# Moving the group-number load behind the first weighting of rows, and the rescale of the sums behind the second

### What does this kernel compute?

```python
def gat_conv(x, src, dst, W, a_src, a_dst, b):
    H, C = a_src.shape
    h = (x @ W).reshape(-1, H, C)
    alpha_s = jnp.einsum('nhc,hc->nh', h, a_src)
    alpha_d = jnp.einsum('nhc,hc->nh', h, a_dst)
    e = jax.nn.leaky_relu(alpha_s[src] + alpha_d[dst], NEG_SLOPE)
    m = jax.ops.segment_max(e, dst, num_segments=N)
    ex = jnp.exp(e - m[dst])
    s = jax.ops.segment_sum(ex, dst, num_segments=N)
    alpha = ex / (s[dst] + 1e-16)
    out = jax.ops.segment_sum(h[src] * alpha[:, :, None], dst, num_segments=N)
    return out.reshape(-1, H * C) + b
...
h = jnp.maximum(_layernorm(x, axis=-1), 0.0)
x = x + _L0_gnn_ref(h, ...)   # two gat_conv
...
x = x + _L3_gnn_ref(h, ...)   # e times the edge weight, relu at the end
```

### Which lines change?

The load of the 16 group numbers moves from the start of VectorE's step to behind `rows0`. The rescale of the sums, with its wait for `factor`, moves from ahead of `rows0` to behind `rows1`, directly ahead of `add0`. The list of named steps is reordered to match. No operation is added or removed.

```diff
-        V = (["rescale", "rows0"] + scored + ["rows1", "add0", "add1", "add2", "add3", "col1", "carried", "carry",
+        V = (["rows0"] + scored + ["rows1", "rescale", "add0", "add1", "add2", "add3", "col1", "carried", "carry",
...
-                        gs = None
-                        if sums:
-                            _, gs = nc.values_load_multi_w_load_instructions(
-                                od["gof"][0:1, bass.ds(a.n * STEP, STEP)], engines=[ENG.DVE], min_val=0, max_val=NB,
-                                skip_runtime_bounds_check_because="the table is clamped to NB on the chip")
-
                         def add(*us):
...
                         if sums:
-                            done("factor", a)
-                            to = acc2[:, :, bass.ds(gs[0], 1), 0:W].rearrange("p a o (h f) -> p (a o) h f", h=H)
-                            v.did("rescale", eng.tensor_tensor(to, to, factor[:, :, :, :].to_broadcast([P, 2, H, CW]),
-                                                               ALU.mult))
                             eng.wait_ge(act, s.at("alphas", a))
-                        else:
-                            v.skip("rescale")
                         weigh_rows(0)
+                        gs = None
+                        if sums:
+                            _, gs = nc.values_load_multi_w_load_instructions(
+                                od["gof"][0:1, bass.ds(a.n * STEP, STEP)], engines=[ENG.DVE], min_val=0, max_val=NB,
+                                skip_runtime_bounds_check_because="the table is clamped to NB on the chip")
                         if scores:
...
                         weigh_rows(1)
+                        if sums:
+                            done("factor", a)
+                            to = acc2[:, :, bass.ds(gs[0], 1), 0:W].rearrange("p a o (h f) -> p (a o) h f", h=H)
+                            v.did("rescale", eng.tensor_tensor(to, to, factor[:, :, :, :].to_broadcast([P, 2, H, CW]),
+                                                               ALU.mult))
+                        else:
+                            v.skip("rescale")
                         add(0, 1, 2, 3)
```

### Where does the old version spend its time?

How to read it: one execution, slowest core, us unless ns; L and a number is a source line. 1 busy time by engine, 2 the same in 40 slices (tenths; PEclk the granted TensorE clock), 3 DMA queues, 4 the chain that set the end, 5 groups by cost and what they waited for, 6 DMA issues and landing times. The chain is left out here.

```text
span 8374.2 us, 130883 instructions
## 1 busy us (share of the span) xinstructions
PE 5232.4 (62%) x21517; PEld 3770.8 (45%) x21518; DVE 5899.1 (70%) x16005; ACT 3418.0 (41%) x7806; POOL 4766.9 (57%) x5092
## 2 busy tenths in 40 slices
PE   1455541357777467777456777774888885467775
PEld 1344440145555245555344555553666664244443
DVE  4877774467777667777578888886555556577777
ACT  0122220057777167777134444442222221266664
POOL 0477772077777077776055555551777774277774
PEclk8555555578888578888878888887888887588777
DMA  4233331245555145555065555562444443255553
GB/s 153 77 105 102 102 103 40 62 127 135 135 134 132 30 130 134 135 136 122 12 193 167 164 166 168 165 170 61 110 111 111 111 112 70 65 137 135 135 135 94
DMA packets 608540, 981.03 MB, mean 117 GB/s; under 512 B 315833, under 2 KB 370550, under 8 KB 608026
## 3 DMA queue, kind: packets, MB, share of 16 engines
q0 software_dynamic: 248160, 655.67, 29.5%
q1 hardware_dynamic: 359898, 299.06, 12.6%
q10 hardware_dynamic: 416, 25.60, 0.9%
HBM read 945.69 MB, written 60.94 MB: 120 GB/s over the span
## 5 line engine op out<-in xcount | busy, mean ns | idle before, releaser
L1488 POOL DMA_INDIRECT ad_ring<-tab_qv,ad_idx x816 | 774.7, 949 | 945.2 <-PE ad_po L1690 285.1
L458 POOL DMA_INDIRECT recs_s<-plc_recr,plc_posu x784 | 774.4, 988 | 528.1 <-DVE plc_ohl L405 289.4
L1028 POOL DMA_INDIRECT at_ring<-tab_s,at_idx x816 | 780.8, 957 | 467.1 <-DVE acc L1041 215.1
L1028 POOL DMA_INDIRECT at_ring_0b<-tab_s,at_idx_0b x816 | 784.2, 961 | 455.8 <-issue 206.4
L1028 POOL DMA_INDIRECT at_ring_0a<-tab_s,at_idx_0a x816 | 785.0, 962 | 445.8 <-issue 206.4
L1836 POOL DMA_INDIRECT ae_ring<-tab_a,ae_idx x816 | 798.0, 978 | 353.8 <-issue 178.8
L438 PE MATMUL plc_got<-plc_base_sb,plc_lot 128*128 128x25 f32 x1568 | 488.0, 399 | 501.9 <-DVE plc_ohh L406 301.0
L438 PEld LDWEIGHTS plc_got<-plc_base_sb,plc_lot 128*128 128x128 f32 x1568 | 393.1, 311 | 593.8 <-issue 312.1
L1188 PE MATMUL at_po<-at_rows,at_hot 128*128 128x260 f32 x1632 | 556.0, 499 | 109.5 <-DVE at_begin L101 80.6
L1674 PE MATMUL ad_pk<-node_a,ad_hr 128*128 x1632 | 462.9, 433 | 236.2 <-DVE ad_prod L1547 138.3
L1188 PE MATMUL at_po_0b<-at_rows_0b,at_hot_0b 128*128 128x264 f32 x1632 | 507.8, 464 | 114.7 <-DVE at_begin_0b L101 100.7
(11 more groups left out here) (495 smaller groups left out, 13428.8 us busy)
## 6 DMA issues: line engine op xcount, KB each, us to landing
plc_krow<-keyrow_f SPq DMA_DIRECT2D x98, 512.0 KB
plc_lrow<-lorow_f SPq DMA_DIRECT2D x98, 512.0 KB
at_rr_0a<-relrow_d SPq DMA_DIRECT2D x102, 256.0 KB
at_rr_0b<-relrow_d SPq DMA_DIRECT2D x102, 256.0 KB
ad_rr<-relrow_d SPq DMA_DIRECT2D x102, 256.0 KB
ae_feat<-attr_pad SPq DMA_DIRECT2D x816, 32.0 KB
at_rr<-relrow_s SPq DMA_DIRECT2D x102, 256.0 KB
attr_pad<-in_edge_attr_dram ACTq DMA_DIRECT2D x1, 25000.0 KB
```

The lines of the kernel that those rows point to most:

```text
L458: eng.indirect_dma_start(out=order["s"]["recs"], out_offset=bass.IndirectOffsetOnAxis(ap=posu[:, k:k + 1], axis=0), in_=recr[:, k, :], in_ ...
L1028: eng.indirect_dma_start(out=ring[:, t.slot * STEP + u, :], out_offset=None, in_=table, in_offset=bass.IndirectOffsetOnAxis(ap=idx[:, t.sl ...
L1488: eng.indirect_dma_start(out=ring[:, t.slot * STEP + u, :], out_offset=None, in_=table, in_offset=bass.IndirectOffsetOnAxis(ap=idx[:, t.sl ...
```

### How fast was the old version?

| | |
|---|---|
| time, median of 3 runs | 8390.69 us (8373.0 to 8395.02) |
| profiled execution, its own time | 8376.16 us |
| its span | 8374.2 us, mean granted TensorE clock 0.748 |
| TensorE busy | 5232.4 us (62%) |
| VectorE busy | 5899.1 us (70%) |
| ScalarE busy | 3418.0 us (41%) |
| GpSimd busy | 4766.9 us (57%) |
| first fused pass (0a): gathers of the ring | 785.0 us busy, mean 962 ns, 206.4 us idle as "issue" |

### What happened to the run time?

New time over old: 1.0106, so slower.

| | before | after |
|---|---|---|
| median | 8385.91 us (10 runs) | 8477.33 us (9 runs, 8447.78 to 8497.94) |
| ratio of the times | | 1.0106, 95% interval 1.0091 to 1.0121 |
| profiled execution, its own time | 8376.16 us | 8465.42 us |
| its span | 8374.2 us | 8463.4 us |
| VectorE busy | 5899.1 us | 5907.2 us |

The kernel became 91 us slower. VectorE has 8 us more of busy time, so the loss is waiting.

The account below looks back on a forecast made before the run. The loop was taken as bound by VectorE's work from y to exp, then the ScalarE and TensorE chain to y. Two passes at 33 us and the last at up to 10, taken as +68, gave 8459 us, range 8415 to 8500.

Parts of the forecast that it names:

- VectorE has slack before y: Just before y in the first fused pass, VectorE idles about 2.0 us a turn waiting for transposed scores, 97.2 us in all.
- Moving the load gains nothing: Ahead of y: first weighting of rows comes about 1.9 us earlier, the wait before y grows by as much.
- The rescale lengthens y to exp: Moving the rescale puts 0.71 us between y and exp, partly absorbed; about 0.65 us a turn in the first two passes.
- Every turn of these passes loses 0.65 us, 33 us a pass: Each of the first two passes loses about 0.65 us a turn, 33 us for 51 turns.
- The last pass loses 0 to 0.2 us a turn: Last pass: additions already wait 0.8 us a turn for TensorE, so it loses 0 to 0.2, up to 10 us.
- The sum: Three fused attention passes together: +66 to +76 us, less a little where gathers pace early turns; +68 taken.

### Why was the prediction right in the time and wrong in a step?

The prediction said 8459 us with a range of 8415 to 8500; the median is 8477.33 us, 91 us above the kernel before, where 68 were forecast.

Two marks divide a turn of the loop. y is the VectorE step that starts the running maxima as soon as TensorE has transposed the scores; exp is ScalarE's exponential. Of the three changed passes of 51 turns, the first and the second are the layers of the first GAT, and the last is the last layer.

**The main cause.** The rescale of the sums, about 0.7 us of VectorE, left a place where VectorE waits anyway and came to stand between y and exp, in a chain that closes the loop from turn to turn. With the rescale alone moved the kernel took 8446.64 us, ratio 1.0087 (1.0055 to 1.0120) to the kernel before. With the first weighting of rows first, then the load and the rescale, all still ahead of y, it took 8376.63 us, ratio 0.9994 (0.9984 to 1.0004). And a second operation of the rescale's size cost nothing in the old place (8370.59 us, ratio 0.9979), but 334 us more in the new one (8811.61 against 8477.33 us).

**VectorE has slack before y: right.** It waited there 97.2 us in 1000 us of the first pass before, and 180.6 us after. With load and rescale behind the first weighting, which then came earlier, exp to y took 6.97 us in the second pass, as before: y waits for the exponential of the turn before and what follows from it, and not for the first weighting.

**Moving the load gains nothing: right.** With load and rescale behind the first weighting and ahead of y, the wait before y grew from 97.2 to 146.3 us in the first pass, and the time stayed.

**The rescale lengthens y to exp: right in kind and nearly in size.** 0.65 us were forecast for the first two passes. In their ordinary turns, those with under 9 us at 1.2 GHz, this part took 13.49 us before and 14.07 us after in the first, 0.58 us more, and 0.65 us more in the second. Over all 49 turns that were counted it is 0.87 and 0.72 us more.

**Every turn of these passes loses 0.65 us, 33 us a pass: this step failed.** It took the other part of the loop, exp to y, as fixed. In ordinary turns that part became 0.69 us shorter, 6.99 to 6.30 us, so that such a turn did not lengthen at all: 20.47 us before, 20.37 after. The six matmuls in it that join the table scores took 1.65 us at a granted clock of 0.50, which is 1.2 GHz, and in an ordinary turn after the change 0.97 us with 0.91 as the mean of the stretch, most of it at 2.4 GHz. What lengthened were other turns: 24 of 49 in the first pass and 11 in the second, against 0 and 2 before, with a mean of 22.2 us. 24 turns of 22.26 us and 25 of 20.37 us make 1043.5 us, against 1003.2 us for 49 turns before, and that is the first pass's 40 us.

Half of these 24 turns lose their time ahead of exp, and half behind it. In 12 of them the clock fell to 1.2 GHz in the wait ahead of the third group of reducing matmuls: in the one shown the group took 3.69 us instead of 2.04, VectorE's additions wait for it, and y to exp took 15.32 us in the mean. In the other 12 y to exp was ordinary, 13.99 us. The end of the fourth group ran at 1.2 GHz, 3.02 us instead of 2.04, and TensorE transposed the exponential 1.46 us after its start instead of 0.56; exp to y took 8.12 us. In both kinds the joining matmuls were back at 1.65 us.

Ahead of the fall in the turn shown, TensorE had waited 1.96 us for VectorE. Waits of 2.0 us at the same point of the kernel before did not end in a fall in any of the 49 turns of the first pass, so the wait alone doesn't decide it.

The Trainium skill, "TensorE: Matmul & The Clock Gate", section "HAM oscillation — how this bites in real kernels", describes a loop whose matmuls come in short bursts, and whose long DMA waits between them throttle TensorE again, so that each burst starts at the low rate. The trace agrees in part: the group behind the wait shown started at 1.2 GHz and took 3.69 us. But this happened in 12 of 49 turns, and the waits here are for VectorE and about 2 us long, where those of the section's example last about 3 to 5 us.

**The last pass loses 0 to 0.2 us a turn: right.** Its 49 turns took 1002.9 us against 999.7. There additions had waited 23.1 and 16.4 us for TensorE before the change, and 8.2 and 8.4 us after.

**The sum came near in part by luck.** The three passes lost 61 us, where 68 were forecast. But the first lost 41 us and the second 15, where 33 were forecast for each, and the median moved by 91 us.

**How far the clock carries the cost: read from the traces, not shown by a run.** With 8 unused matmuls a turn, placed where TensorE waits, the kernel before took 8375.71 us and the changed one 8421.09 us, 45 us apart instead of 91, and the long turns fell from 24 to 5 in the first pass and from 11 to 8 in the second. That speaks for the clock. But in the profiled executions of these two kernels the three passes lost 55 us, hardly less than the 61 without the extra matmuls, and the second pass lost 28 us instead of 15. So the long turns account for the first pass's loss as it was profiled, and no run shows that the loss goes when they go. The rise with the size of the delay is steep: 0.7 us a turn cost 91 us, twice that 424 us (8811.61 against 8387.28 for the kernel before measured beside it), at a granted clock of 0.68 in the first pass instead of 0.83.

**What stays open.** The changed passes hold 61 of the 89 us between the two profiled executions; 27 us lie in the dot-product and edge passes, which were not changed and which the forecast put at nothing. The dot-product pass ranged from 1610.9 to 1639.8 us in the seven other kernels profiled, without regard to what was changed, and took 1644.8 us in this one. So the profiles don't show whether a median of 91 us is made of more long turns than in the profiled execution. And why the additional fall of the clock comes in some turns, and mostly in pairs with one ordinary turn between them in the first pass, was not settled.

### What carries over to other kernels?

Ask of each place in an engine's program order whether the loop's chain runs through it: the same 0.7 us operation was free where VectorE waits for scores and cost about 1% of the kernel behind that wait. A register load in front of a wait isn't a gain to be had by moving it; the wait grows by what the load gave up. Where TensorE changes between 1.2 and 2.4 GHz within a turn, don't multiply a delay by the number of turns: part of it may come back as matmuls that now meet the high clock, and further delay may cost several times its own length. And look at every kind of long turn before naming where it loses: here half of them lost their time ahead of the exponential and half behind it.

### What did the runs show of the hardware?

- A delay of 0.58 to 0.65 us between y and exp left 63 of 98 turns of the first two passes as long as they were, and in them the stretch at 1.2 GHz came to lie elsewhere in the turn: the joining matmuls went from 1.65 to 0.97 us.
- In the 49 turns of the first pass before the change TensorE never waited longer than 2.04 us at a time, and its clock still fell to 1.2 GHz once in every turn, for 6.8 us.
- The response to the delay was far from linear: 91 us for one operation of 0.7 us a turn in the chain, 424 us for two.
- Eight extra matmuls a turn cut the time at 1.2 GHz from 6.8 to 4.9 us a turn in the first pass and left the mean turn at 20.45 us; they spread its length from 19.2 to 22.0 us.
- The load of 16 registers, 68.4 us of idle time on VectorE in 49 turns when it stands at the start of a step, disappears as a wait of its own when it stands behind a 1.2 us operation.
- The stretch ahead of the attention passes took 1682 us at a granted clock of 0.54 and 1683 us at 1.00.
